# A graph-network stack on one core: the last block's sums by halves, layer 1 of unit 0 amid unit 1, zeros multiplied first, signs and two mask pairs moved

**Profile.** The page is one execution under the profiler, slowest core; times in us unless marked ns, Lnnn a source line. Parts: engine busy times, 40 slices in busy tenths (PEclk is TensorE's granted clock), DMA queues, the critical chain, the costliest instruction groups (busy, mean ns, idle before and its releaser), DMA issues.

```text
span 583.9 us, 6625 instructions
## 1 busy us (share of the span) xinstructions
PE 557.7 (96%) x2346; PEld 249.1 (43%) x2346; DVE 394.0 (67%) x778; ACT 222.9 (38%) x348; POOL 16.0 (3%) x46
## 2 busy tenths in 40 slices
PE   4999998999999999999999999999999999999991
PEld 1235433444344443344335433444545555454550
DVE  5799999991569663659873032747776878768775
ACT  5899748450083830449510000033123231322312
POOL 0000000000000000000000000000020101010100
PEclk9999999999999999999999999999999999999996
DMA  8999897989995006999999992187979879898000
GB/s 310 427 386 417 363 370 284 374 345 430 406 429 223 0 1 255 430 428 429 415 380 430 430 427 121 25 354 283 391 315 382 314 296 380 322 384 323 34 10 10
DMA packets 14102, 180.01 MB, mean 308 GB/s; under 512 B 1648, under 2 KB 1776, under 8 KB 3568
## 3 DMA queue, kind: packets, MB, share of 16 engines
q1 hardware_dynamic: 13680, 178.48, 75.5%
q0 software_dynamic: 384, 1.05, 0.5%
HBM read 178.48 MB, written 1.05 MB: 307 GB/s over the span
## 4 chain that ended last, share of the span: by engine, by line
PE 75%; DVE 15%; ACT 6%; DVEq 1%; issue 1%; DMA 1%; POOL 0%; ACTq 0%
PE PS L381 23%; PE PS L495 19%; PE PS L437 14%; PE PS L508 10%; DVE tally L827 9%; ACT H_buf L621 3%; PE PS L373 2%; PE PS L468 2%; ACT pos L633 1%; PE PS L342 1%; PE PS L345 1%; PE PS L475 1%; DVE tally L825 1%; PE PS L483 1%; DVEq L823 1%
## 5 line engine op out<-in xcount | busy, mean ns | idle before, releaser
L381 PE MATMUL PS<-ring,H_buf 128*128 128x512 f32 x448 | 195.3, 594 | 0.0
L827 DVE SCALAR_TENSOR_TENSOR tally<-ring,tally 128x2048 bf16<-128x2048 f32 x56 | 128.4, 2292 | 4.5
L381 PEld LDWEIGHTS PS<-ring,H_buf 128*128 128x128 f32 x448 | 84.2, 190 | 105.6 <-issue 105.5
L633 ACT ACTIVATE pos<-ring 128x2048 fp32r<-128x2048 f32 x64 | 122.3, 1911 | 5.8 <-DMA ring<-in_at 0.7
L495 PE MATMUL PS<-ring,H_buf 128*64 128x512 f32 x512 | 113.8, 596 | 0.3 <-issue 0.3
L437 PE MATMUL PS<-ring,H_buf 128*64 128x512 f32 x384 | 84.4, 594 | 0.0
L926 DVE TENSOR_SCALAR pos<-ring 128x1024 fp32r<-128x1024 f32 x128 | 79.8, 686 | 5.3 <-issue 3.5
L495 PEld LDWEIGHTS PS<-ring,H_buf 128*64 128x64 f32 x512 | 35.3, 137 | 68.6 <-issue 68.6
L508 PE MATMUL PS<-pos,H3HL 128*128 128x512 f32 x256 | 63.5, 399 | 0.6 <-DVE pos L926 0.6
L508 PEld LDWEIGHTS PS<-pos,H3HL 128*128 128x128 f32 x256 | 46.6, 188 | 18.6 <-issue 7.9
L437 PEld LDWEIGHTS PS<-ring,H_buf 128*64 128x64 f32 x384 | 26.8, 137 | 52.3 <-issue 52.0
(11 more groups left out here) (128 smaller groups left out, 357.0 us busy)
## 6 DMA issues: line engine op xcount, KB each, us to landing
ring<-in_at SPq DMA_DIRECT2D x82, 2048.0 KB, 11.0
ring<-in_at SPq DMA_DIRECT2D x8, 512.0 KB, 8.4
out<-X POOLq DMA_DIRECT2D x8, 128.0 KB, 5.1
W<-in_weights SPq DMA_DIRECT2D x1, 1012.0 KB, 20.8
X<-in_x SPq DMA_DIRECT2D x2, 256.0 KB, 3.2
X<-in_x SPq DMA_DIRECT2D x1, 512.0 KB, 8.7
T<-in_biases SPq DMA_DIRECT2D x1, 225.0 KB, 22.4
```

Of the source, the lines that this page charges most:

```text
L381: ins = pe.matmul(PS[:, bank, :], H_buf[:, u * UC + q, (0, D)[k - 1]:(2 * D, 3 * D)[k - 1]], ring[:, slot, q, :], start=first and q == 0, ...
L633: nc.scalar.activation(pos[:, 0:4, :], ring[:, uses[n][3], h * 4:h * 4 + 4, :], ACT.Sign, accum_out=sgn_col[:, at_ + h:at_ + h + 1]).then_ ...
L827: ins = dve.scalar_tensor_tensor(tally4[:], A, 0.0, tally4[:], ALU.is_gt, ALU.add)
```

**Old kernel.**

| | before |
|---|---|
| median of 3 runs | 587.25 us |
| time of the profiled execution | 586.03 us |
| its span | 583.9 us |
| TensorE busy | 557.7 us (96%) |
| TensorE weight loads | 249.1 us (43%), over the matmuls |
| VectorE busy | 394.0 us (67%) |
| ScalarE busy | 222.9 us (38%) |
| DMA | 180.01 MB, mean 308 GB/s |
| chain that ended last | TensorE 75%, VectorE 15%, ScalarE 6% |

**Task.**

```
h = relu(layernorm(x)); x = x + (1 - 0.1*h - 0.01*sum(h * (adj @ h), axis=1))      # layer 0
h = relu(layernorm(x)); x = x + (adj @ h) @ W1                                      # layer 1
h = relu(layernorm(x)); x = x + adj @ (h @ W2) + b2                                 # layer 2
h = relu(layernorm(x))                                                              # layer 3
d = diag(adj);  A = adj - diag(d)
edge = gru_cell(concat([(A > 0) @ h, (A < 0) @ h]), h, edge weights)
hw = h @ Wg
e+ = leaky_relu(concat([(A > 0) @ hw, (A < 0) @ hw]) @ a);  e- likewise, swapped
att = softmax(where(A > 0, e+, where(A < 0, e-, -9e15)), axis=1)
node = gru_cell((att * A) @ hw, h, node weights)
x = x + d*edge + d*node

gru_cell: r = sigmoid(ir + hr); z = sigmoid(iz + hz); n = tanh(inn + r*hn); (1 - z)*n + z*h
```

**Patch.** At the start TensorE multiplies zeros 14 times; the sweep of layer 1 over unit 0 stands between the halves of layer 0's sweep over unit 1; the last x load is issued behind unit 1. ScalarE's square root for the norms of blocks 1 and 2 stands one and two units later among its signs. In the last block A @ h is summed in two halves of 256 columns, the first ahead of the gates, the second behind them; the node cell is made by halves, gates are added up in SBUF, results are added into X scaled by half the diagonal, and two stores replace one. Two mask pairs stand at other places in VectorE's order. The diff, cut (declarations of semaphores and most unchanged lines left out):

```diff
 PUT_OFF = (5, 2)
-SWEEPS = NORMS
+WAKE = 14
+TAIL_AT = {2: 2, 3: 3}
+SWEEPS = ((0, 0, 0, UC), (0, 1, 0, UC // 2), (1, 0, 0, UC), (0, 1, UC // 2, UC), (1, 1, 0, UC), (0, 2, 0, UC), (0, 3, 0, UC),
+          (1, 2, 0, UC), (1, 3, 0, UC))
...
         LOW, HIGH = slice(0, D), slice(D, 2 * D)
+        LAST_A = (2, 1)
+        U_LAST = [PS[:, bank, 0:G3] for bank in (0, 3)]
+        HALVES = (slice(0, IT // 2), slice(IT // 2, IT))
         G1, U1 = PS[:, 6:7, :], PS[:, 0, :]
...
         low = H2.rearrange("p (k t) d -> p k t d", k=4)
+        last = H2.rearrange("p (c k t) d -> p c k t d", c=2, k=4)
         H3HL = sb("H3HL", [P, RT, 2 * D], F32R)
...
         saved = sb("saved", [P, 4, BLK])
+        half_d = sb("half_d", [P, 2, IT])
         tally4 = sb("tally4", [P, 4, BLK], BF16)
...
                     sp.dma_start(ring[:, slot_of[(0, 0, u)], cs, :], at[0, u, :, cs, :]).then_inc(part_loaded[u][k], 16)
-                if u == 0:
-                    load_x(2)
+            load_x(2)
             for i, (n, slot, before) in enumerate(loads):
...
-            def store(b):
-                pool.wait_ge(out_ready, (b + 1) * IT)
-                pool.dma_start(out[:, b * IT:(b + 1) * IT, :], X[:, b * IT:(b + 1) * IT, :]).then_inc(stored, 16)
+            def store(lo, hi):
+                pool.wait_ge(out_ready, hi)
+                pool.dma_start(out[:, lo:hi, :], X[:, lo:hi, :]).then_inc(stored, 16)
...
                 if b > 0:
-                    store(b - 1)
-            store(NB - 1)
-            pool.wait_ge(stored, 16 * NB)
+                    store((b - 1) * IT, b * IT)
+            store(RT - IT, RT - IT // 2)
+            store(RT - IT // 2, RT)
+            pool.wait_ge(stored, 16 * (NB + 1))
...
-                for layer, u in SWEEPS:
+                for layer, u, lo, hi in SWEEPS:
                     slot = uses[u][3]
...
                         wait_unit(pe, u)
-                    for q in range(UC):
+                    for q in range(lo, hi):
                         c = u * UC + q
...
                         ins.then_inc(used, 1)
+            def wake():
+                pe.wait_ge(zeros_made, 1)
+                for _ in range(WAKE):
+                    ins = pe.matmul(PS[:, NOTE, :], tally[:, 0, 0:P], tally[:, 0, :], start=True, stop=True)
+                ins.then_inc(waked, 1)
...
+            def half_products(k, h):
+                n = 2 * PER + k
+                _, b, u, slot = uses[n]
+                j = k % UN
+                cols = slice(h * BLK // 2, (h + 1) * BLK // 2)
+                wait_unit(pe, n)
+                if u == diag_unit(b):
+                    pe.wait_ge(diag_cleared, b + 1)
+                for q in range(UC):
+                    half = slice(D * (q % 2), D * (q % 2) + D)
+                    ins = pe.matmul(PS[half, LAST_A[h], cols], H3[:, u * UC + q, :], ring[:, slot, q, cols],
+                                    start=j == 0 and q < 2, stop=j == UN - 1 and q >= UC - 2)
+                if j == UN - 1:
+                    ins.then_inc(sums_a, 1)
+            def half_attended(h):
+                pe.wait_ge(half_saved, h + 1)
+                pe.wait_ge(t_ready, NB - 1)
+                pe.wait_ge(g_ready, NB - 1 + h)
+                for k in range(IT // 2):
+                    it = h * IT // 2 + k
+                    pe.matmul(U_LAST[k], saved[:, 0, it * P:(it + 1) * P], v2_sb[:], start=True, stop=True)\
+                        .then_inc(value_gates, 1)
             def last_block(b):
                 k = b * UN
-                plain_products(k)
-                plain_products(k + 1)
+                half_products(k, 0)
+                half_products(k + 1, 0)
                 mask_products(k)
                 mask_products(k + 1)
-                plain_products(k + 2)
+                half_products(k + 2, 0)
+                half_products(k + 3, 0)
                 pe.wait_ge(t_ready, b)
...
                 gates_above(b)
-                plain_products(k + 3)
-                attended_gates(b)
+                half_attended(0)
+                for j in range(UN):
+                    half_products(k + j, 1)
+                half_attended(1)
...
+            wake()
             pe.wait_ge(consts_made, 1)
...
+            def save_half(h):
+                act.wait_ge(sums_a, NB + h)
+                cols = slice(h * BLK // 2, (h + 1) * BLK // 2)
+                nc.scalar.copy(saved[:, 0, cols], PS[:, LAST_A[h], cols]).then_inc(half_saved, 1)
+            def copy_gates():
+                nc.scalar.copy(T1[:, :, 0:2 * D], G4[:, :, N_RZ:N_RZ + 2 * D]).then_inc(gates_copied, 1)
+            def a3_half(h):
+                act.wait_ge(g_ready, NB + h)
+                nc.scalar.activation(TH[:, 1, HALVES[h], :], T1[:, HALVES[h], 0:2 * D], ACT.Tanh, scale=0.5).then_inc(r_ready, 1)
+            def a4_half(h):
+                act.wait_ge(pn_ready, NB + h)
+                nc.scalar.activation(last[:, 1, 2, HALVES[h]], last[:, 1, 1, HALVES[h]], ACT.Tanh).then_inc(n_ready, 1)
             def save_p(b):
...
                         save_a(b)
+                    else:
+                        nc.scalar.copy(T1[:, :, 2 * D:G3], b_in_sb.rearrange("p (o d) -> p o d", o=1).to_broadcast([P, IT, D]))
+                        save_half(0)
                     save_hT(b, 0)
-                    if b < NB - 1:
-                        save_p(b)
-                save_p(NB - 1)
+                    save_p(b)
                 a1(NB - 1, G4, IT)
+                copy_gates()
                 act.wait_ge(edge_pn_ready, 1)
-                nc.scalar.activation(NN[:, 0], PN[:, 0], ACT.Tanh).then_inc(edge_n_ready, 1)
-                save_a(NB - 1)
-                a2(NB - 1, U4, IT)
-                a3(NB - 1, IT)
-                act.wait_ge(pn_ready, NB)
-                nc.scalar.activation(NN[:, 1], PN[:, 1], ACT.Tanh).then_inc(n_ready, 1)
+                nc.scalar.activation(last[:, 0, 2], last[:, 0, 1], ACT.Tanh).then_inc(edge_n_ready, 1)
+                a3_half(0)
+                save_half(1)
+                a4_half(0)
+                a3_half(1)
+                a4_half(1)
...
                     signs(n)
-                if b > 0 and u == 1:
+                if b > 0 and u == TAIL_AT.get(b, 1):
                     deviations(norms_before(0, b - 1), IT)
...
                 if u == UN - 1:
+                    if b == 0:
+                        dve.wait_ge(waked, 1)
                     dve.drain()
...
             def d6(t, n):
+                d6_sums(n)
+                d6_result(t, n)
+            def d6_sums(n):
                 dve.drain()
...
                 dve.tensor_tensor(NN[:, 0, 0:n, :], NN[:, 0, 0:n, :], NN[:, 1, 0:n, :], ALU.add)
+            def d6_result(t, n):
                 dve.drain()
...
-                dve.scalar_tensor_tensor(RH[:, 0], TH[:, 0, :, 0:D], 1.0, G4[:, :, E_HN:E_HN + D], ALU.add, ALU.mult)
-                dve.drain()
-                dve.scalar_tensor_tensor(PN[:, 0], RH[:, 0], 0.5, G4[:, :, E_IN:E_IN + D], ALU.mult, ALU.add).then_inc(edge_pn_ready, 1)
-            def last_node(v, t):
-                dve.wait_ge(r_ready, v + 1)
-                dve.scalar_tensor_tensor(RH[:, 1], TH[:, 1, :, 0:D], 1.0, G4[:, :, N_HN:N_HN + D], ALU.add, ALU.mult)
-                dve.drain()
-                dve.scalar_tensor_tensor(PN[:, 1], RH[:, 1], 0.5, T1[:, :, 2 * D:G3], ALU.mult, ALU.add).then_inc(pn_ready, 1)
-                dve.wait_ge(n_ready, v + 1)
-                finish_cell(1, t).then_inc(out_ready, IT)
-            def finish_cell(k, t):
-                dve.tensor_tensor(OO[:, k], H3[:, t, :], NN[:, k], ALU.subtract)
-                dve.drain()
-                dve.scalar_tensor_tensor(OO[:, k], TH[:, k, :, D:2 * D], 1.0, OO[:, k], ALU.add, ALU.mult)
-                dve.drain()
-                dve.scalar_tensor_tensor(RH[:, k], OO[:, k], 0.5, NN[:, k], ALU.mult, ALU.add)
-                dve.drain()
-                dve.tensor_tensor(RH[:, k], RH[:, k], last_dim(dN[:, t], IT, D), ALU.mult)
-                dve.drain()
-                return dve.tensor_tensor(X[:, t, :], X[:, t, :], RH[:, k], ALU.add)
+                RH, PN = last[:, 0, 0], last[:, 0, 1]
+                dve.scalar_tensor_tensor(RH, TH[:, 0, :, 0:D], 1.0, G4[:, :, E_HN:E_HN + D], ALU.add, ALU.mult)
+                dve.drain()
+                dve.scalar_tensor_tensor(PN, RH, 0.5, G4[:, :, E_IN:E_IN + D], ALU.mult, ALU.add).then_inc(edge_pn_ready, 1)
+            def half_diagonal(t):
+                dve.tensor_scalar(half_d[:, 0, :], dN[:, t], 0.5, None, ALU.mult)
+                dve.tensor_scalar(half_d[:, 1, :], dN[:, t], -0.5, None, ALU.mult)
+            def add_scaled(c, s, k):
+                dve.drain()
+                for it in range(s.start, s.stop):
+                    ins = dve.scalar_tensor_tensor(X[:, RT - IT + it, :], last[:, c, 3, it, :], half_d[:, k, it:it + 1],
```

(65 more changed lines are left out.)

**Estimate beforehand.** The prediction took TensorE, busy 96% of the span, to bound the kernel. Start and middle together 5.3 us and end 3.7 us summed to minus 9.0 of 587.25 us: 578.2 us, range 576.2 to 581.5.

**Effect.** Faster: a run takes 1.3% less time than it did.

The changed kernel takes 579.01 us (median of 4 runs) against 586.81 us for the kernel before beside it; the ratio is 0.9866, with a 95% interval from 0.9849 to 0.9883. One of those four executions took 1186.83 us, which nothing here explains; it is left out of the ratio, and the median of the other three is 578.89 us. The profiled execution took 578.81 us with a span of 576.8 us, 7.1 us less than before.

The account below looks back on a forecast made before the run.

Parts of the forecast that it names:

- All three gains: First block 2.4 us; with the middle of pass 0, 5.3 us together; end of the kernel 3.7 us.
- TensorE bounds the kernel: Whole kernel: TensorE busy 96% of the span; only its idle time or the stretch after its last long product pays.
- The start gives 2.4 us: First block: x load moved behind unit 1, 8 matmuls into idle time; block ends at about 37.2 instead of 39.6 us.
- 14.8 and 22.5 us: First block: from about 14.8 us TensorE's remaining 52 matmuls take 22.5 us.
- The zeros give nothing: Before 12 us: zeros spare half-rate matmuls, which are hidden behind the loads; gain about nothing.
- start and middle together give 5.3 us: First block and middle of pass 0: earlier loads and saves; of 5.8 us together 5.3 remain.
- some 0.5 us of the first wait would remain: Middle of pass 0: first save, about 90.3 us, still some 0.5 us late for a TensorE 2.4 us ahead.
- one correction: First block and middle of pass 0: first save still some 0.5 us late, so 5.3 of 5.8 us remain.
- Products of 256 columns cost half: Last block: 256-column products should cost half; the 128-column ones took 0.055 us a record.
- the strongest way to a slower kernel: Last block: 256-column products cost as much as 512-column ones, 7 us more per half, about 592 us; slower: chance 0.02.
- The gates come 3.5 us earlier: Last block: half of the sums come after the gates, ready some 3.5 us earlier; TensorE ends at about 571.5 us.
- VectorE's cell then binds, and the last block gives 3.7 us: End: VectorE's cell sets the end, near 576.5 instead of 580.3 us; minus 3.7 us.

**Why the prediction was nearly right, and where its terms were off.**

The main cause of the faster kernel is that ScalarE's square roots for blocks 1 and 2 stand later among its signs, so that TensorE no longer waits 2.15 and 1.23 us for ScalarE's saves: this is 3.0 of the 7.1 us that the span lost, and it lets the start's 1.5 us through. With the square roots alone put back the kernel took 584.19 us against 579.01. With square roots and start both put back it took 583.34 us; from there the square roots alone bring it to 579.64, 3.7 us less, and the new start then to 579.01. The last block gives another 2.7 us. The forecast was 578.2 us, a gain of 9.0 us; the measured time is 579.01 us. All three gains exist; the start's and the last block's were sized too large. That the forecast is only 0.8 us off is in part luck: its terms are together 1.9 us larger than the 7.1 us that the span lost, but it set out from the median of 587.25 us, which lies 1.2 us above the execution of 586.03 us whose rows the terms were read from.

- *TensorE bounds the kernel, and a change pays by its idle time or by what lies behind its last product.* Right. TensorE's busy time grew by 5.4 us, and the span shrank by 7.1.
- *The start gives 2.4 us.* It gave 1.54 us: block 1 starts at 38.07 instead of 39.61 us. The mechanism was right (a run from 13.99 instead of 18.00 us), but the forecast let TensorE reach unit 3 without asking when unit 3 lands; it waits 0.54 us there at 27.62 us. Without that wait the block would have ended at about 37.5 us, near the forecast's 37.2 (whose own terms, 14.8 and 22.5 us, add up to 37.3). With the start put back alone the kernel took 579.64 us, so the start is worth 0.6 us by the medians and 0.7 in the trace, because waits at the first tail and ahead of pass 2 take back most of it.
- *The zeros give nothing.* Right as far as the time shows: without them the kernel took 579.06 us.
- *ScalarE's saves ahead of the tails of blocks 2 and 3 come at about 90.3 and 116 us, and start and middle together give 5.3 us.* The saves ended at 89.83 and 115.52 us, and the sum was 4.64 us, smaller mainly by the start's mis-sizing. That some 0.5 us of the first wait would remain was about right in size (0.38 us), wrong in its releaser: TensorE waits there for VectorE's product of the block before, which frees the PSUM bank and ends at 90.89 us, not for ScalarE's save. The forecast treated the save as the only condition of that tail.
- *The parts were summed as if they were independent, with one correction.* They are not. With square roots and start both put back the kernel took 583.34 us, with the square roots alone 584.19: without the moved square roots the new start gains nothing. The forecast had the mechanism (a save at a time of ScalarE's own), but not that the start's gain hangs on it. In the kernel with the square roots alone put back the longer wait even had a price of its own: after 3.74 us of it the granted clock was 0.50 until beyond 98 us, and the second tail came 1.2 us later than with the start put back too.
- *Products of 256 columns cost half.* Right: 0.115 us a record against 0.228, and with it fell the strongest way to a slower kernel that the forecast named, a 256-column product as dear as one of 512 columns.
- *The gates come 3.5 us earlier.* They came 3.0 us earlier, counted from the block's first product (17.6 instead of 20.6 us). About 0.4 us went into the last mask products, 4.37 us for 16 records where 4.01 were needed before: the weights of the last of them waited 0.55 us for VectorE's mask instead of 0.19, as mask pairs now come later in VectorE's order. TensorE's last product ends at 568.63 us; with the 4.4 us that the block begins earlier added back this is 573.0, and not the forecast's 571.5, but TensorE does not set the end.
- *VectorE's cell then binds, and the last block gives 3.7 us.* That VectorE binds was right: with three quarters of the second half's sum left out the kernel took 578.95 us, no less than 579.01 beyond the spread. The size was 2.7 us in the trace, and with the old last block put back the kernel took 581.83 us, 2.8 more. Two things were missed. VectorE does the three last operations of the block before after the gates begin, so the softmax starts 1.63 us behind the gates' first product instead of 0.97. And the additions into X are 16 small operations: two of 64 elements take 0.48 us and four 0.87 to 1.06, about 0.24 us each, where the whole result of 256 elements took 0.43. The gain is the earlier gates; the cell itself, from softmax to the last addition, is 13.3 us long against 13.5.

On that last point: operations of 128 elements took 0.29 us and of 256 elements 0.42, which is 0.16 us fixed and about 1 ns an element. The Trainium skill, page "VectorE: DVE Perf Modes", section "The TRN2 errata — SBUF-src ops pay a fixed extra latency per instruction", says that an operation pays a fixed cost whatever its size, measured at about 150 cycles; at the 0.96 GHz that the page gives for VectorE this is 0.156 us, an estimate. This trace agrees with 0.16 us.

**What to carry to other kernels.**

A wait of the bounding engine for another engine's late step has a clock of its own: making the bounding engine faster ahead of it only lengthens the wait, so mend the late step first, or both together, and then look for the next condition on the same instruction. In an engine that works in order, put work which is ready ahead of a wait for another engine, and keep urgent copies out of its shadow. Splitting a tail to overlap it pays as far as the start of the chain moves; smaller pieces on an engine with a fixed cost per operation gain little by themselves.

**What the runs showed of the hardware that was not expected.**

TensorE slowed down after a single wait in kernels that keep it 97% busy. In the kernel with the square roots put back, after 3.74 us of waiting the granted clock was 0.50 (1.2 of 2.4 GHz), and 8 small records took 1.97 instead of 1.08 us; after 4.48 us, in the kernel with the short second half, 4 records took 1.65 instead of 0.92 us at a granted clock of 0.51. After 2.15 us, in the kernel before, it stayed at 1.00, with 1.10 us for 8 records. So a lengthened wait can cost more than its own length: here TensorE's work took 2.7 us more on top of the 3.74, of which 1.2 us reached the next tail.
